# Score products of 192 columns over joined keys, and rotary tables made by GpSimd, in a gated two-block transformer

### What is the reference?

```python
# first block: queries = layernorm(x), keys = values = ctx
q = queries @ wq_w + wq_b
k = concat([keys @ wk_w + wk_b, mk])        # 64 own keys, 128 memory keys
v = concat([values @ wv_w + wv_b, mv])
attn = softmax(q @ k.T / 8)                 # per head, 192 columns
x = x + tanh(g_xattn[0]) * ((attn @ v) @ wo_w + wo_b)
# second block, six layers
for i in range(6):
    q, k, v = split(shift(x) @ Wqkv[i])
    q = l2norm(q) * q_scale[i]
    k = l2norm(k) * k_scale[i]
    q = q * cos * scale + rotate_half(q) * sin * scale
    k = k * cos / scale + rotate_half(k) * sin / scale
    x = x + softmax(mask(8 * q @ k.T)) @ v @ Wo[i]
    x = x + ffn(shift(x))
# third block: attention over ctx; fourth block: mixture of experts
```

### What was edited?

The keys of the first cross attention lie in one buffer per slot as 192 neighbouring columns for each head and sequence (memory keys and own keys; own and memory for every second head), so that a block of scores is eight products of 64 rows by 192 columns. ScalarE writes the turned memory keys into four places instead of one, at the start; one slot lies in the space of the rotary layers' qkv weights, whose first load then waits for the last scores that read it. VectorE adds the key bias in four smaller operations for each tile instead of two. Two buffers that were allocated twice and used once become single.

The rotary tables are made by GpSimd in two products at the end of a layer's first pass, with the factor 8 worked into the constants once at the start, where VectorE made them in six at the start of the second pass. The scales are loaded ahead of the query weights, and the value weights behind the tile load of the second pass.

```diff
@@ -44,6 +44,7 @@
     CONSTS[_name] = (_at, _n)
     _at += _n
 NCONST = _at
+QCOS, QSIN = CONSTS["qcos"][0], CONSTS["qsin"][0]
 
 
 def build(nc, x, ctx, g_xattn, g_ffn, wq_w, wq_b, wk_w, wk_b, wv_w, wv_b, mk, mv, wo_w, wo_b,
@@ -140,7 +141,8 @@
         xs = sb("xs", [P, 2, D])
         xcT = sb("xcT", [P, 2, P])
         big = sb("big", [P, 2, HP, 2, P])
-        kT = sb("kT", [P, HP, P])
+        kbuf = [sb("kbuf%d" % i, [P, 12 * P]) for i in range(2)]
+        kT = kbuf[0][:, 0:HP * P].rearrange("p (h t) -> p h t", h=HP)
         V = sb("V", [P, 2, HP * DK])
         e = sb("e", [P, 4, 512])
         pT = sb("pT", [P, 2, 512])
@@ -167,9 +169,9 @@
         big2 = sb("big2", [P, 1024])
         sqb = [big2[:, 0:512], big2[:, 512:1024]]
         xsd = sb("xsd", [P, 2, D])
-        xsf = sb("xsf", [P, 2, FT, D])
+        xsf = sb("xsf", [P, 1, FT, D])
         fxn = sb("fxn", [P, FT * D])
-        hT = sb("hT", [P, 2, 3, FT * P])
+        hT = sb("hT", [P, 1, 3, FT * P])
         ssc = sb("ssc", [P, 32])
         tiny = sb("tiny", [P, 2])
         xh = sb("xh", [P, 32])
@@ -180,7 +182,12 @@
         xsx = sb("xsx", [P, 2, 2, D])
         xcx = sb("xcx", [P, 2, 2, P])
         x_q = [bq[:, 1024 * i:1024 * i + 1024].rearrange("p (h t) -> p h t", h=HP) for i in range(2)]
-        x_k = [kT, bq[:, 2048:3072].rearrange("p (h t) -> p h t", h=HP)]
+        x_k = [[wqkv[:, 12 * P * i:12 * P * i + 12 * P] for i in range(2)], [kbuf[i][:, :] for i in range(2)]]
+
+        def key_rows(v):
+
+            return v.rearrange("p (u b c) -> p u b c", b=BT, c=3 * P)
+
         x_v = [V, bq[:, 3072:4096].rearrange("p (b n) -> p b n", b=BT)]
         x_pT = [pT[:, 0, 0:384], pT[:, 1, 0:384], sqb[0][:, 0:384], sqb[1][:, 0:384]]
         x_nm = sb("x_nm", [P, 8, 2])
@@ -434,7 +441,7 @@
                     sp.dma_start(wo[:, :, :], Wo[l, :, :].rearrange("(c p) n -> p c n", p=P)).then_inc(sem("wo_in"), 16)
                 if part == "scales":
                     if not isinstance(l, int):
-                        sp.wait_ge(sem("tables"), l)
+                        sp.wait_ge(sem("tables"), l * 2)
                         past_waits(sp, "went_on")
                     sp.dma_start(qs[:, 0, :], pbc(q_scale[l, :])).then_inc(sem("wq_in"), 16)
                     sp.dma_start(qs[:, 1, :], pbc(k_scale[l, :])).then_inc(sem("wq_in"), 16)
@@ -507,6 +514,7 @@
                     x_tile(i * 2 + par, par)
 
             sp.wait_ge(sem("edge"), 1)
+            past(sp, "x_s", 4 * (NT - 1))
             for part in ("q", "scales", "k", "v", "o"):
                 attention_weights(0, part)
             sp.wait_ge(sem("hT_one"), 1)
@@ -525,7 +533,7 @@
                         for wst, src in ((wst1, w1), (wst3, w3), (wst2, w2)):
                             sp.dma_start(wst, src.rearrange("e i d -> i e d")).then_inc(sem("exp_loaded"), 16)
                     else:
-                        for part in ("q", "scales", "k", "v"):
+                        for part in ("scales", "q", "k"):
                             attention_weights(p.layer, part)
                 elif p.at == 6 and not isinstance(p.layer, int):
                     ffn_weights(p.layer, "down")
@@ -533,6 +541,8 @@
                 else:
                     tile_load(p.n)
                 if not isinstance(p.layer, int):
+                    if p.at == 1:
+                        attention_weights(p.layer, "v")
                     if p.at == 3:
                         attention_weights(p.layer, "o")
                     if p.at == 4:
@@ -589,6 +599,9 @@
             nc.gpsimd.tensor_scalar(var[:, :], var[:, :], EPS, None, ALU.add).then_inc(sem("n_eps"), 1)
             pool.wait_ge(sem("n_eps"), 1)
             nc.gpsimd.tensor_tensor(rstd[:, :], var[:, :], nhalf, ALU.pow).then_inc(sem("n_rstd"), 1)
+            for name in ("qcos", "qsin"):
+                nc.gpsimd.tensor_scalar(const(name), const(name), QK_SCALE, None, ALU.mult).then_inc(sem("tempered"), 1)
+            pool.wait_ge(sem("tempered"), 2)
 
             def x_body(n, a, b, c, d):
                 def probs(tile, s):
@@ -680,6 +693,13 @@
                     past(pool, "d_nt", a.g * 4 + 3)
                     nc.gpsimd.tensor_tensor(y, y, w, ALU.mult).then_inc(sem("d_nt"), 1)
                 unit(a, 0)
+                if p.begins(0):
+                    pool.wait_ge(sem("wq_in"), p.layer * 48 + 48)
+                    past(pool, "d_r", p.layer * (NT * 4))
+                    past_waits(pool, "went_on")
+                    nc.gpsimd.tensor_tensor(rc_[:, :, :], K[:, QCOS:QCOS + 2 * DK].rearrange("p (w d) -> p w d", w=2), qs[:, :, :], ALU.mult).then_inc(sem("tables"), 1)
+                    turned = qs[:, :, :].rearrange("p w (a d) -> p w a d", a=2)[:, :, ::-1, :]
+                    nc.gpsimd.tensor_tensor(rs_[:, :, :].rearrange("p w (a d) -> p w a d", a=2), K[:, QSIN:QSIN + 2 * DK].rearrange("p (w a d) -> p w a d", w=2, a=2), turned, ALU.mult).then_inc(sem("tables"), 1)
 
             all_layers(pool, step)
             pool.wait_ge(sem("y_ready"), NT * (DEPTH + 1))
@@ -738,7 +758,11 @@
             nc.scalar.copy(bandb[:, :, :], const("band").unsqueeze(1).broadcast_to([P, HP, S])).then_inc(sem("cast"), 1)
             for i in range(2):
                 act.wait_ge(sem("mk_T"), i + 1)
-                nc.scalar.copy(mkT[:, 4 * i:4 * i + 4, :].rearrange("p h m -> p (h m)"), pt_[:, :]).then_inc(sem("mk_c"), 1)
+                for slot in range(2):
+                    for bb in range(BT):
+                        mem = key_rows(x_k[slot][i])[:, :, bb, :].rearrange("p u (z m) -> p u z m", m=MEM)[:, :, 0::2, :]
+                        last = nc.scalar.copy(mem, pt_[:, :].rearrange("p (u a m) -> p u a m", a=2, m=MEM))
+                last.then_inc(sem("mk_c"), 1)
 
             def x_body(n, a, b, c):
                 def exps(s, par):
@@ -1015,7 +1039,12 @@
                                 past(dve, "x_s", a.g * 4 - 4)
                             nc.vector.tensor_tensor(x_q[a.par][:, hs, :], pj[0][:, :].rearrange("p (h t) -> p h t", h=4), bc(qb[:, hs], P), ALU.add).then_inc(sem("x_ev"), 1)
                         elif what == "k":
-                            nc.vector.tensor_tensor(x_k[a.par][:, hs, :], pj[0][:, :].rearrange("p (h t) -> p h t", h=4), bc(kb[:, hs], P), ALU.add).then_inc(sem("x_ev"), 1)
+                            for u in range(2):
+                                own = key_rows(x_k[a.par][i])[:, u, :, P:2 * P].rearrange("p b (a t) -> p a b t", a=2)
+                                src = pj[0][:, 2 * P * u:2 * P * u + 2 * P].rearrange("p (a b t) -> p a b t", a=2, b=BT)
+                                bias = bc(kb[:, 4 * i + 2 * u:4 * i + 2 * u + 2], BT)
+                                last = nc.vector.tensor_tensor(own, src, bc(bias, S), ALU.add)
+                            last.then_inc(sem("x_ev"), 1)
                         else:
                             if i == 0:
                                 past(dve, "x_pv", a.g * 4 - 4)
@@ -1091,16 +1120,7 @@
                 h, x = p.even_round(3), p.odd_round(2)
 
                 if p.begins(1):
-                    dve.wait_ge(sem("wq_in"), p.layer * 48 + 48)
-                    past(dve, "d_r", p.layer * (NT * 4))
-                    past_waits(dve, "went_on")
-                    for w, (cn, sn) in enumerate((("qcos", "qsin"), ("kcos", "ksin"))):
-                        temper = 1.0 if w else QK_SCALE
-                        nc.vector.scalar_tensor_tensor(rc_[:, w, :], const(cn), temper, qs[:, w, :], ALU.mult, ALU.mult)
-                        nc.vector.scalar_tensor_tensor(rs_[:, w, 0:32], const(sn)[:, 0:32], temper, qs[:, w, 32:64], ALU.mult, ALU.mult)
-                        last = nc.vector.scalar_tensor_tensor(rs_[:, w, 32:64], const(sn)[:, 32:64], temper, qs[:, w, 0:32], ALU.mult, ALU.mult)
-                    last.then_inc(sem("tables"), 1)
-                    dve.wait_ge(sem("tables"), p.layer + 1)
+                    dve.wait_ge(sem("tables"), p.layer * 2 + 2)
                     past_waits(dve, "went_on")
 
                 def rope(i):
@@ -1424,15 +1444,10 @@
                         for a2 in range(2):
                             for par in range(2):
                                 r = slice(par * 64, par * 64 + 64)
-                                c0 = a2 * 256
-                                mm(x_sc[s % 2][par][:, c0:c0 + MEM], x_q[b.par][r, 2 * s + a2, :], mkT[r, 2 * s + a2, :], start=True, stop=True)
-                        for a2 in range(2):
-                            for par in range(2):
-                                r = slice(par * 64, par * 64 + 64)
-                                c0 = MEM + a2 * S
                                 for bb in range(BT):
                                     q = slice(bb * 64, bb * 64 + 64)
-                                    last = mm(x_sc[s % 2][par][q, c0:c0 + S], x_q[b.par][r, 2 * s + a2, q], x_k[b.par][r, 2 * s + a2, q], start=True, stop=True)
```

(2 more changed lines are left out.)

### What does the profiler show before the change?

The page is one execution under the profiler, slowest core; times in us unless marked ns, Lnnn a source line. Parts: engine busy times, 40 slices in busy tenths (PEclk is TensorE's granted clock), DMA queues, the critical chain, the costliest instruction groups (busy, mean ns, idle before and its releaser), DMA issues.

```text
span 4295.3 us, 149337 instructions
## 1 busy us (share of the span) xinstructions
PE 4059.3 (95%) x51369; PEld 2852.6 (66%) x51369; DVE 3527.9 (82%) x7208; ACT 3002.5 (70%) x6790; POOL 2866.7 (67%) x3633
## 2 busy tenths in 40 slices
PE   5999998999999999999999999999999999788799
PEld 4777775666666666666666666666666666566665
DVE  4666666899988998899988998899999999577566
ACT  2555555888778887888877888788878888455322
POOL 2333336888778887788877887788878888455300
PEclk9999999999999999999999999999999999888699
DMA  3000010000000001000010000000010000000000
GB/s 88 6 7 6 7 30 22 9 10 7 26 20 10 8 10 28 15 10 8 13 30 11 7 10 23 22 8 10 7 34 12 10 7 8 20 12 12 2 10 10
DMA packets 162228, 64.82 MB, mean 15 GB/s; under 512 B 121556, under 2 KB 156128, under 8 KB 162016
## 3 DMA queue, kind: packets, MB, share of 16 engines
q1 hardware_dynamic: 162016, 62.05, 5.7%
HBM read 26.54 MB, written 2.10 MB: 7 GB/s over the span
## 4 chain that ended last, share of the span: by engine, by line
POOL 40%; PE 29%; issue 24%; DVE 5%; POOLq 2%; SPq 1%; ACT 1%; DVEq 0%; DMA 0%; ACTq 0%
POOL qn L633 9%; POOL qn L622 7%; POOL big L633 6%; POOL e L628 5%; POOL big L622 3%; PE pj L1491 3%; PE pp L1449 3%; PE po L1464 2%; PE pj L1558 2%; PE sc L1846 2%; PE pj L1483 2%; PE pj L1532 1%; PE po L1470 1%; POOL rstd L644 1%; POOL qn L719 1%
## 5 line engine op out<-in xcount | busy, mean ns | idle before, releaser
L1558 PE MATMUL pj<-wqkv,xcT 128*128 128x512 f32 x1536 | 807.6, 608 | 36.1 <-DVE big L1119 21.9
L633 POOL TENSOR_TENSOR qn<-qn,big 128x512 f32<-128x512 f32 x384 | 490.8, 1278 | 295.8 <-DVE big L1119 295.7
L794 ACT ACTIVATE big<-pj 128x512 f32<-128x512 f32 x768 | 473.6, 617 | 93.5 <-PE pj L1558 84.4
L1119 DVE TENSOR_TENSOR big<-pj,ropes 128x512 f32<-128x512 f32 x768 | 522.6, 680 | 0.0
L1125 DVE TENSOR_REDUCE ss<-big 128x8 f32<-128x512 f32 x768 | 516.0, 672 | 6.6 <-ACT big L794 6.6
L633 POOL TENSOR_TENSOR big<-big 128x512 f32<-128x512 f32 x384 | 486.2, 1276 | 21.3 <-DVE big L1119 21.2
L1711 PEld LDWEIGHTS pp<-wo,oT 128*128 128x128 f32 x3072 | 357.3, 191 | 161.0 <-issue 83.4
L628 POOL TENSOR_TENSOR e<-e,rc 128x512 f32<-128x512 f32 x384 | 400.7, 1044 | 58.0 <-DVE rc L1149 57.9
L622 POOL TENSOR_TENSOR qn<-qn,ny 128x512 f32<-128x512 f32 x384 | 396.9, 1044 | 7.5
L622 POOL TENSOR_TENSOR big<-big,ny 128x512 f32<-128x512 f32 x384 | 396.7, 1044 | 7.5
L1711 PE MATMUL pp<-wo,oT 128*128 128x128 f32 x3072 | 393.9, 281 | 1.6 <-ACT oT L817 1.2
(11 more groups left out here) (325 smaller groups left out, 10083.3 us busy)
## 6 DMA issues: line engine op xcount, KB each, us to landing
wqkv<-in_L_ffn_Wqkv SPq DMA_DIRECT2D x18, 512.0 KB, 3.5
xsd<-Y SPq DMA_DIRECT2D x192, 32.0 KB
xsd<-Y SPq DMA_DIRECT2D x384, 15.8 KB
xsf<-Y SPq DMA_DIRECT2D x96, 64.0 KB
xsf<-Y SPq DMA_DIRECT2D x192, 31.5 KB
xsx<-Y SPq DMA_DIRECT2D x64, 64.0 KB, 1.8
xsx<-CT SPq DMA_DIRECT2D x64, 64.0 KB, 1.9
wo<-in_L_ffn_Wo SPq DMA_DIRECT2D x6, 512.0 KB, 4.3
```

The costliest lines, as they stand in the source:

```text
L633: nc.gpsimd.tensor_tensor(U[a.par][i], U[a.par][i], t2b[i % 2], ALU.add).then_inc(sem("d_add"), 1)
L794: nc.scalar.activation(sqb[i % 2], pj[i % 2][:, :], ACT.Square).then_inc(sem("d_sq"), 1)
L1119: nc.vector.tensor_tensor(t2v, swapped, sin, ALU.mult).then_inc(sem("d_r"), 1)
L1558: mm(pj[i % 2][:, :], xcT[:, a.par, :], wqkv[:, i * 512:i * 512 + 512], start=True, stop=True).then_inc(sem("d_ch"), 1)
```

### How long did it take before?

| | busy us | share of the span | instructions |
|---|---|---|---|
| TensorE (PE), matmul | 4059.3 | 95% | 51369 |
| TensorE weight load (PEld) | 2852.6 | 66% | 51369 |
| VectorE (DVE) | 3527.9 | 82% | 7208 |
| ScalarE (ACT) | 3002.5 | 70% | 6790 |
| GpSimd (POOL) | 2866.7 | 67% | 3633 |

### What was predicted before the run?

TensorE was taken to bound the first cross attention (busy 559.61 of 560 us), with layer starts mattering elsewhere. The terms: 4307 - 25 (scores) - 25 (layer starts) + 3.5 (copies) = about 4261 us; predicted 4262 us, range 4242 to 4288.

### Faster or slower?

The kernel now needs 1.1% less time.

The changed kernel takes 4252.73 us (median of 4 runs, 4245.7 to 4261.15) against 4307.46 us before (4 runs, 4304.13 to 4309.27): ratio 0.9886, 95% interval 0.9869 to 0.9903. It is 55 us faster. The profiled execution took 4245.7 us, with a span of 4243.9 us.

A forecast was written before the change was run, and what follows sets the result against it.

The forecast's parts named there:

- the term for the layers' starts: At five layer starts, tables on GpSimd let VectorE start some 3.5 us earlier and shorten the half-speed stretch: about 25 us saved.
- The score products: First cross attention: a block of scores falls from 1.04 to 0.84 us without the shape change, saving about 25 us.
- The feared case: Cross attention: 192-column products overlap only two by two, 1.5 us a block, 57 us more, about 4340 us; slower given 0.04.
- The sum for that stage: First cross attention: 0.2 us saved in each of 4 blocks over 32 tiles, about 25 us, all on TensorE.
- The four smaller key additions: First cross attention: VectorE's key additions become four smaller ones, claimed to be off the path; no time given.
- The copies at the start: Before TensorE may start: memory keys copied eight times, not twice, each about 0.59 us, costing 3.5 us.
- the clock: Layer starts: part of TensorE's half-speed stretch after its wait goes, within the about 5 us saved per start.
- The first layer's start: Start of the first layer: the tables' change was claimed to give under 1 us.
- The later value weights: In the layers: value weights loaded later still arrive before their chunk; no time given.

### Why was the prediction right, and which term was too small?

The time was forecast at 4262 us with a range of 4242 to 4288 us, and the kernel takes 4252.73 us. The direction and the two causes were right; the term for the layers' starts was too small.

**The main cause.** Two parts, each of which works alone, make the 55 us. With the scores of 192 columns alone the kernel took 4279.78 us against 4300.33 us before on the same chip (20.6 us less); with the tables by GpSimd and the new load order alone it took 4274.01 us (26.3 us less). The first saves changes between products of different shape on TensorE, which bounds the cross attention: a block of scores takes 0.81 us instead of 1.04 us. The second cuts a wait of TensorE at each layer's start from 3.8 to 1.0 us, and the half-speed stretch behind it is gone. The two gains sum to 46.9 us; the ratios multiply to 0.9897, where the whole has 0.9886 (0.9869 to 0.9903) and, measured again, 0.9876 (0.9860 to 0.9893).

**The score products: right, and the reason was tested.** The prediction said that streaming stays at 0.64 us in a block and that what falls is the change between 64 x 128 and 64 x 64 products: 1.04 to 0.84 us. It fell to 0.81 us. With the old keys and only the memory products cut in two by sequence, so that all products use a quarter of TensorE, a block takes 0.83 us with 32 records instead of 24, and the kernel took 4272.56 us against 4300.33 us. The first own-key products behind the memory ones take 0.04 us there and 0.20 us in the kernel before. So it is the change of shape and not the number of products. The Trainium skill, "TensorEngine Tiling (Array Packing)", section "Key Properties", says that changing the tiling mode, not just the tile, drains TensorE; by that rule the trace agrees, with 0.2 us less in a block that has one kind of product. The feared case, in which 192-column products overlap only two by two (1.5 us a block), did not come.

**The sum for that stage: right in part by luck, as two errors offset each other.** 25 us were forecast and 24.4 us came. A block saves 0.23 us and not 0.2, which would be 29 us over 32 tiles. But the saving of one of four blocks is mostly lost: TensorE now waits 0.22 us a round, 6.3 us in 28 rounds of the steady part, for VectorE's addition to X. A steady round is 0.7 us shorter, 4 x 0.23 less 0.22. The prediction gave the whole saving to TensorE and had no wait for VectorE in it; with 0.2 us less of cover this one operation is on the path. The four smaller key additions are not, as forecast.

**The copies at the start: right.** 3.5 us forecast for eight copies instead of two. The last copy ended 3.1 us later (43.96 against 40.90 us), and the first scores came 3.2 us later.

**The layers' starts: right mechanism, too small.** 5 us for each start were forecast, and the spacing of the layers fell from 494.9 to 488.1 us on average (last four): 6.8 us. VectorE begins with the tables 4.3 us earlier (0.6 us behind its last operation of the pass instead of 4.9 us), where 3.5 us were forecast. TensorE's wait fell by only 2.8 us (3.81 to 1.01): it is now for GpSimd's next operand, which stands behind the tables, and each table product takes GpSimd 0.46 us and not 0.3. What was under-sized is the clock, of which the prediction let only a part come back. Before, the granted clock was 0.50 from 1172.5 to 1179.3 us, and TensorE was busy for 6.01 us of that: 3.0 us lost, an estimate from that row. After, it stays at 1.00 there: 2.8 + 3.0 = 5.8 us. The other 1 us is mostly a second stretch of 3.4 us at 0.50 in the middle of two of the four layers before (1.7 us each, 0.85 us on average), which no layer of the changed kernel had in this execution. This second part cannot be put down to the tables: with them made by GpSimd and only the load order put back, all four layers had it. In the timed runs the tables part is worth 26.3 us, with an interval of 18 to 32 us, which is less than five times 6.8 us. In its trace the layers are 30.4 us shorter in all, and the third block, with unchanged code, took 442.0 us where the kernel before took 434.9 us. The first layer's start was put at under 1 us; with the tables part alone its spacing fell by 0.2 us.

**Why six tiny operations cost 4.3 us: the prediction took this from the row as a fact, and the runs explain it.** In the kernel before, four of the six took 1.04 to 1.11 us and two 0.18 us. The timelines of VectorE and of GpSimd at the second layer's start:

```profile
1169.21 1.07 DVE L1101 SCALAR_TENSOR_TENSOR ropes<-K,qs 128x32 f32<-128x32 f32 x1
1170.21 1.11 DVE L1099 SCALAR_TENSOR_TENSOR ropec<-K,qs 128x64 f32<-128x64 f32 x1
1171.24 0.18 DVE L1100 SCALAR_TENSOR_TENSOR ropes<-K,qs 128x32 f32<-128x32 f32 x1
```

```profile
1169.19 1.04 POOL L628 TENSOR_TENSOR e<-e,rc 128x512 f32<-128x512 f32 x1
1170.20 1.04 POOL L622 TENSOR_TENSOR qn<-qn,ny 128x512 f32<-128x512 f32 x1
```

Each long one ends 0.04 to 0.08 us behind a GpSimd product, and the short ones come when GpSimd has ended its last (1171.24 us). With the same tables made by VectorE in two products, each ended 0.15 us behind a GpSimd product that had started just before it, and took 1.17 and 1.12 us against 0.284 us at best. That kernel's ratio to the kernel before was 0.9905, where the changed kernel had 0.9886 and 0.9876: 8 to 12 us more, with overlapping intervals. TensorE's wait at a layer's start was 1.78 us in it. The Trainium skill, "SBUF — State Buffer", section "Who interferes with whom", says that a VectorE instruction with two SBUF inputs contends with a GpSimd instruction that reads SBUF, under an exclusive lock; the trace agrees, with 1.17 us for a product that stands behind one of 1.04 us. VectorE's chunk products with the same tables read the other input from PSUM and keep their 0.68 us.

**The later value weights: said to arrive in time, and they do.** With the old load order alone the kernel took 4253.10 us against 4244.52 us beside it, with overlapping intervals and the same wait of 1.01 us at a layer's start. That the order is worth something was not shown, nor excluded: of the 15.2 us between the two profiled executions, 8.4 us lie in the third block, whose code is the same.

### What carries over to other kernels?

In a stage that TensorE bounds, count the changes between tile shapes as well as the columns: cutting a product into two quarter-size ones can pay if its neighbours are quarter-size too, and it needs no new layout. A short VectorE operation with both inputs in SBUF costs as much as the GpSimd operation that it meets, so merge such operations or give them to GpSimd where its queue has room. Behind the operand that TensorE needs next would be the better place, as its wait of 1.0 us is for that operand; this was not tried. And a wait of TensorE of some 4 us is to be priced with the slow stretch behind it, which here was worth as much as the wait: 3.0 us against 2.8 us.

### What did the runs show that was not expected?

- A TensorE wait of 3.8 us was followed by a granted clock of 0.62 over the next 7 us, while waits of 1.0 and of 1.78 us at the same place were followed by 1.00. In the middle of a layer, idle times of 1.9 to 2.6 us were followed by 3.4 us at 0.50 in some executions and not in others: in two of four layers of the kernel before, in none and in one of four in two executions of the changed kernel, in all four with only the load order put back, and in all four with the two table products on VectorE. So the length of the idle time alone does not decide it, and what does stays open.
- VectorE's addition to X in the cross attention (128 x 128, 0.35 us in the last round, when GpSimd is idle) takes 0.98 us in the steady part; it is now what TensorE waits for, 0.22 us a round. By the code, TensorE could go on as soon as the operation ahead of the addition has read the bank; a wait for that earlier signal was not tried.
- Cutting the memory products by sequence, with no new layout, brought the kernel to 4272.56 us, no slower than the joined keys alone with 4279.78 us.
- The third block took 434.9 to 444.9 us in executions of kernels that have the same code there, at a mean granted clock of 0.79 to 0.82: more than the whole effect of a small change.
